# First stage of a four-stage kernel: input and first MLP products in three float32r parts, decay rows two chunks at a time

## The chip, the cores and the metric

One NeuronCore of one Trainium2 chip runs the whole program in one launch. The metric is device time in microseconds. Engines: TensorE (PE for its products, PEld for its weight loads), VectorE (DVE), ScalarE (ACT), GpSimd (POOL), and SyncE (SP), which issues most DMAs. Each works in its own program order and waits for the others by semaphores.

## The reference

Four layers on 4096 tokens (4 x 1024) of 256 numbers: a Mamba-like mixer with an MLP, a mixture of experts, an attention, a second mixture of experts. The change lies in the first:

```python
h = _layernorm(hidden_states, ln_w, ln_b)
zxbcdt = h @ in_proj_w.T
z, x, Bm, Cm, dt = jnp.split(zxbcdt, np.cumsum([D_INNER, D_XB, D_XB, D_INNER]).tolist(), axis=-1)
dt = jax.nn.softplus(dt + dt_bias)
# state = state * exp(dt*A) + dt * x B ; y = state C, step by step over the tokens, 8 heads
y = _ssd_scan(xh, dt, A, Bh, Ch) + Dp[None, None, :, None] * xh
yf = y.reshape(b, l, D_INNER) * jax.nn.silu(z)
yf = yf * jax.lax.rsqrt((yf * yf).mean(-1, keepdims=True) + EPS) * norm_w
mlp = jax.nn.gelu(h @ fc1_w.T + fc1_b, approximate=True) @ fc2_w.T + fc2_b
return yf @ out_proj_w.T + mlp + residual
```

The input product has 1416 columns as it is laid out (z 512, x and B and dt 392, C 512), the first MLP product 1024. Both sum over the 256 numbers of a token: two blocks of 128 (`KD = 2`).

## The kernel before

`mamba_stage` (one core, everything in SBUF) takes the tokens in 8 groups of 512 (`GROUPS`, `GROUP`), each of 4 chunks of 128 (`GT`, `P`). A group is one pass of each engine's body; TensorE and ScalarE loop over the groups in one loop, VectorE and GpSimd have the first and the last group written out. The other stages (`moe_layer`, `attention_stage`) follow behind an all-engine barrier.

TensorE's order is a list, `plan`: T (transposes of H, two units), X (4 units of 392 columns, one per chunk), B (2 units of 512 tokens), C (4), CUM (cumulative sums of the decays), Z (4), F1 (8, the first MLP product), then the chunk part: E, F2, GT and O units mixed with products that have banks of their own, and PAD. A unit writes one of two PSUM banks in turn, PP0 and PP1. `put` waits until the bank's last unit has been read, `take` is the reader's wait until it is full, `read` waits for a reader. X, B, C, Z and F1 go through `wide` (L711 in the profile): one matmul call for each of the two blocks k, in float32.

Around it, in a group:

- ScalarE turns each T bank into HT, with scale and bias (L633). It reads B1, C1, C3, Z (Silu, L647) and F1 (gelu, L650), then makes EXPS from CAT, and per chunk the decays EDEC (L661) and ECT.
- VectorE reads X into XB (L352), makes DTR, DT and DA (L365), reads B0, C0, C2 and CUM. From CUM's rows it makes LT, and from that LX (8 rows of decays per chunk) and LX2 (4) for all four chunks at once (L391). `norm_u` of the group before follows. Per chunk: `mlp` (sum into U, L409), `before` (W = EDEC * PG, L421), `carry` (Y1, STATE, G1; L432 first), `projected`. `norm_x`, `norm_h`, `write_h` prepare the next group's H; `moments_u` ends the group.
- GpSimd makes inverse deviations (L520, L522), XNB (L542), adds UN to X, and per chunk XDT, XEND, CTS (L574) and XSKIP.
- TensorE's `before(c)` multiplies ONESR by LX and adds the mask in bfloat16 into PL (L730, L732), SIDE by LX2 into E (L737), then F2 and PG. `outputs(c)` makes PST and PY (L768, L770). `turn` and `project` follow (L778, L711).

LX, LX2, SIDE, ONESR and LT are of type float32r, a float32 rounded on writing that TensorE multiplies in a cheaper form; their products are the only ones of this stage in that form. At the start, ahead of group 0, VectorE clears the upper half of LX and LX2 (L493, L494) and prepares the constants.

Of the kernel before, what the change touches and what calls it, by code (L numbers as in the profile page):

```python
# [4 lines left out]
F32 = mybir.dt.float32  # L5
F32R = mybir.dt.float32r
# [7 lines left out]
P = 128  # L14
# [89 lines left out]
def mamba_stage(nc, X, x_dram, w_in, ln_w, ln_b, dt_bias, a_log, d_skip, norm_w, w_out,  # L104
# [3 lines left out]
    with ExitStack() as ctx:  # L108
# [4 lines left out]
        WIN = sb("WIN", [P, KD, CEND])  # L113
        WF1 = sb("WF1", [P, KD, INTER])
# [9 lines left out]
        LX = sb("LX", [P, N32, P], F32R)  # L124
        LX2 = sb("LX2", [P, N32 // 2, P], F32R)
        ROWS = sb("ROWS", [P, N32])
        PAIRS = sb("PAIRS", [P, N32 // 2])
        SIDEF = sb("SIDEF", [P, P])
# [23 lines left out]
        HT = sb("HT", [P, KD, GROUP])  # L152
# [14 lines left out]
        EXPS = sb("EXPS", [P, 3, N32])  # L167
# [4 lines left out]
        W = [sb(f"W{n}", [P, HEADS, P]) for n in range(2)]  # L172
        CTS = [sb(f"CTS{n}", [P, HEADS // 2, P]) for n in range(2)]
# [6 lines left out]
        G1 = sb("G1", [P, D_INNER])  # L180
        SQ = sb("SQ", [P, D_INNER])
# [6 lines left out]
        UN = sb("UN", [P, GT, D])  # L188
# [10 lines left out]
        act_prep = sem("act_prep")  # L199
        x_in = sem("x_in")  # L200
# [69 lines left out]
        PREPARED = 16  # L270

# [3 lines left out]
        def _(sp):  # L275
# [6 lines left out]
            for dst, src in ((DSK[:, :], d_skip), (TRI[:, :], tri_d), (MASKF[:, :], mask_d),  # L282
                             (ROWS[:, :], rows_d), (PAIRS[:, :], pairs_d), (SIDEF[:, :], side_d),
# [13 lines left out]
        def _(v):  # L297
# [29 lines left out]
            def write_h(j):  # L327
                v.wait_ge(rstd, j * 2 + 2)
                for c in range(GT):
# [17 lines left out]
            def body(i, first, last):  # L347
# [39 lines left out]
                for c in range(GT):  # L387
                    n = 2 * N32
                    for out, row, k in ((LX, ROWS, HEADS), (LX2, PAIRS, HEADS // 2)):
                        at = slice(c * k, (c + 1) * k)  # L390
                        ins = V.tensor_tensor(  # L391
                            out[0:n, at, :],
                            LT[0:n, :].bitcast(F32).unsqueeze(1).to_broadcast([n, k, P]),
                            row[0:n, at].unsqueeze(2).to_broadcast([n, k, P]), ALU.mult)
                    ins.then_inc(lx_ready, 1)
                V.tensor_scalar(STATE[:, :, :], STATE[:, :, :],
# [15 lines left out]
                def before(c):  # L412
# [6 lines left out]
                    if c >= 2:  # L419
                        v.wait_ge(y_ready, i * GT + c - 1)  # L420
                    V.tensor_tensor(  # L421
# [39 lines left out]
                before(0)  # L461
                before(1)
                carry(0)
# [29 lines left out]
            V.memset(LX[64:, :, :].bitcast(F32), 0.0).then_inc(prep, 1)  # L493
            V.memset(LX2[64:, :, :].bitcast(F32), 0.0).then_inc(prep, 1)  # L494
# [5 lines left out]
            V.tensor_copy(SIDE[:, :], SIDEF[:, :]).then_inc(prep, 1)  # L500
# [14 lines left out]
        def _(g):  # L515
# [19 lines left out]
            def body(i, first, last):  # L535
                if not first:
                    g.wait_ge(u_stats, i * GT)
                    inverse_std(2, un_gps, i, u_rstd)
# [72 lines left out]
            input_std(0, 1)  # L611
            g.wait_ge(prep, PREPARED)
# [1816 lines left out]
```

## Time and profile before

| | |
|---|---|
| time, median of 3 runs | 2902.87 us (2902.73 to 2904.5) |
| profiled execution: its time, its span | 2900.36 us, 2898.6 us |
| mean granted TensorE clock | 0.914 |
| busy: PE, DVE, ACT, POOL | 2452.1, 1503.9, 1160.7, 764.6 us |
| first stage: groups 0 to 7, by their first transposes | 12.68 to about 777 us |

"Busy" counts records of work on an engine; TensorE's are pipelined and their ends are modelled, so one record's length is more than the step to the next. The step from record to record says how long a product occupies the engine. Times in rows are from the span's start. The granted clock is 1.00 for 2.4 GHz and 0.5 for 1.2 GHz.

### The profile page before, as it was taken

What the parts mean: (1) busy time and instruction counts of PE and PEld (TensorE: products, weight loads), DVE (VectorE), ACT (ScalarE), POOL (GpSimd) and SP (SyncE); (2) the same over time, 40 slices, a digit from 0 to 9 for tenths busy, and PEclk for the clock granted to TensorE, in tenths of its full rate; (3) what the DMA queues carried; (4) which work ended last, traced back from release to release, by engine and by line L of the source; (5) the groups of instructions that cost most, each with busy time, mean ns of one, the idle gap of its engine ahead of it and who ended that gap; (6) DMA issues with size and microseconds to landing.
All of it is one profiled execution on the core that took longest, in us unless ns stands there. A gap on an engine that the chain in (4) does not pass through costs nothing. (4 is left out here: it accounts for less than half of the span.)

```text
span 2898.6 us, 43136 instructions
## 1 busy us (share of the span) xinstructions
PE 2452.1 (85%) x13864; PEld 1462.2 (50%) x13889; DVE 1503.9 (52%) x3315; ACT 1160.7 (40%) x2406; POOL 764.6 (26%) x976
## 2 busy tenths in 40 slices
PE   7999999999798899803999999999996619999980
PEld 4676566655665577703543343433432615666650
DVE  4544354444443133374779989899841422222227
ACT  3333333333231111122458878888785201111112
POOL 2333233322426033313430030020303361121112
PEclk9999999999869999956999999999998559999995
DMA  3000000000033022233722231222100631111115
GB/s 123 1 0 0 0 0 0 0 0 0 27 110 102 16 86 87 88 117 100 152 89 36 34 45 25 45 38 32 24 2 4 239 105 44 47 44 45 45 44 174
DMA packets 94802, 157.06 MB, mean 54 GB/s; under 512 B 16728, under 2 KB 66232, under 8 KB 94264
## 3 DMA queue, kind: packets, MB, share of 16 engines
q1 hardware_dynamic: 81624, 119.76, 16.3%
q0 software_dynamic: 13056, 35.73, 3.2%
q8 instruction: 70, 1.15, 0.2%
q14 instruction: 52, 0.43, 0.1%
HBM read 98.49 MB, written 63.27 MB: 56 GB/s over the span
## 5 line engine op out<-in xcount | busy, mean ns | idle before, releaser
L2061 DVE TENSOR_REDUCE at_M<-at_MRING 128x1 f32<-128x512 f32 x1024 | 637.0, 685 | 103.3 <-PE at_MRING L2271 99.6
L2178 ACT ACTIVATE at_PB<-at_RING 128x512 f32<-128x512 f32 x1024 | 555.0, 597 | 100.9 <-PE at_RING L2283 74.4
L2299 PE MATMUL at_PO<-at_PB,at_VS 128*17 128x256 f32 x4096 | 321.7, 386 | 10.9 <-ACT at_OS L2185 10.9
L2283 PE MATMUL at_RING<-at_QS,at_KS 49*128 49x512 f32 x1024 | 276.7, 499 | 6.5 <-DMA at_QS<-shift_rows 6.5
L1430 ACT ACTIVATE ex_SG<-ex_PGA 128x176 f32<-128x176 f32 (+1 forms) x146 | 66.8, 457 | 529.5 <-PE ex_PGA L1480 529.5
L1453 DVE TENSOR_TENSOR ex_HH<-ex_SG,ex_PUP 128x176 f32<-128x176 f32 (+1 forms) x146 | 74.9, 513 | 364.8 <-PE ex_PUP L1480 364.8
L2271 PE MATMUL at_MRING<-at_KS,at_QS 48*128 48x512 f32 x1024 | 228.3, 413 | 22.1 <-DMA at_KS<-qk_rows 19.8
L1480 PE MATMUL ex_PGA<-moe_WU,ex_XT 128*128 x584 | 203.9, 472 | 17.8 <-issue 9.9
L2283 PEld LDWEIGHTS at_RING<-at_QS,at_KS 49*128 49x128 f32 x1024 | 111.1, 184 | 206.5 <-ACT at_PB L2178 163.2
L1520 PE MATMUL ex_PY<-moe_WD,ex_HT 128*128 (+1 forms) x864 | 211.2, 380 | 0.0
L1480 PE MATMUL ex_PUP<-moe_WU,ex_XT 128*128 x584 | 195.2, 457 | 0.0
L1993 POOL TENSOR_TENSOR at_FU<-at_FU,at_BO 128x256 f32<-128x256 f32 x32 | 23.1, 734 | 544.2 <-ACT at_FU L2163 544.2
L2299 PEld LDWEIGHTS at_PO<-at_PB,at_VS 128*17 128x17 f32 x4096 | 68.9, 95 | 193.2 <-ACT at_PB L2178 147.7
L1520 PEld LDWEIGHTS ex_PY<-moe_WD,ex_HT 128*128 128x128 f32 (+1 forms) x864 | 153.1, 190 | 15.2
L1418 POOL DMA_INDIRECT expert_rows<-ex_YO,ex_XG x144 | 142.2, 987 | 69.3 <-issue 69.3
L1003 POOL DMA_INDIRECT routed_rows<-moe_XN,rd_POS x128 | 125.7, 982 | 121.8 <-DVE rd_POS L1118 85.4
L1480 PEld LDWEIGHTS ex_PGA<-moe_WU,ex_XT 128*128 128x128 f32 x584 | 100.2, 193 | 87.3 <-issue 83.9
L1416 POOL TENSOR_TENSOR ex_PAUSE<-ex_PAUSE 128x1 f32<-128x1 f32 x144 | 26.6, 185 | 422.7 <-DVE ex_YO L1466 422.7
L2271 PEld LDWEIGHTS at_MRING<-at_KS,at_QS 48*128 48x128 f32 x1024 | 108.2, 189 | 44.7 <-DMA at_KS<-qk_rows 20.2
L661 ACT ACTIVATE mb_EDEC<-mb_PL,mb_NEGL 128x128 f32<-128x128 f32 x256 | 69.6, 383 | 128.7 <-PE mb_PL L732 110.9
L711 PE MATMUL mb_PP<-mb_WIN,mb_HT 128*128 128x392 f32 (+1 forms) x256 | 111.1, 591 | 11.4 <-ACT mb_HT L633 9.0
L711 PE MATMUL mb_PP<-mb_WF,mb_A 128*128 128x256 f32 x512 | 115.7, 379 | 0.0
(265 smaller groups left out, 4042.7 us busy)
## 6 DMA issues: line engine op xcount, KB each, us to landing
ex_XG<-routed_rows SPq DMA_DIRECT2D x160, 128.5 KB, 2.1
cb_GY<-expert_rows SPq DMA_DIRECT2D x32, 512.0 KB, 5.2
at_QS<-qk_rows SPq DMA_DIRECT2D x96, 128.0 KB, 4.7
at_KS<-qk_rows SPq DMA_DIRECT2D x96, 128.0 KB, 7.5
qk_rows<-at_HI SPq DMA_DIRECT2D x16, 512.0 KB
qk_rows<-at_LO SPq DMA_DIRECT2D x16, 512.0 KB
moe_WU<-in_up SPq DMA_DIRECT2D x8, 1024.0 KB
routed_rows<-in_spare SPq DMA_DIRECT2D x2, 2056.0 KB, 14.7
```

Source lines behind the costliest of these rows:

```text
L661: ins = A.activation(EDEC[:, h, :], PL[:, h * P:(h + 1) * P], ACT.Exp, bias=NEGL[:, n:n + 1])
L711: ins = T.matmul(out[:, 0:cols], lhsT_of(k), rhs_of(k), start=(k == 0), stop=(k == ks - 1))
L1003: g_.indirect_dma_start(out=xs, out_offset=bass.IndirectOffsetOnAxis(ap=POS[:, c, t:t + 1], axis=0), in_=XN[:, t // GT, t % GT, :], in_off ...
L1418: g.indirect_dma_start(out=ys, out_offset=bass.IndirectOffsetOnAxis(ap=XG[n][:, D:ROW].bitcast(U32), axis=0), in_=YO[n][:, :], in_offset=N ...
L1453: nc.vector.tensor_tensor(HH[m][:, :], SG[m][:, :], PUP[m][:, 0:hid], ALU.mult).then_inc(hh_ready, 1)
L1480: ins = nc.tensor.matmul(bank[m][:, 0:hid], XT[m][:, k, :], WU[:, e, k, at:at + hid], start=(k == 0), stop=(k == KD - 1))
L1520: ins = nc.tensor.matmul(PY[n % 2][:, 0:D], HT[n % 2][0:HP, c, :], WD[0:HP, here, c, :], start=(c == 0), stop=(c == HC - 1))
L2061: V.tensor_reduce(M2[q % 2][:, e, pair, qt, half:half + 1], MRING[u % NM][:, :], AX.X, ALU.max).then_inc(m_read, 1)
L2178: A.activation(PB[(2 * p + e) % PBUF][:, :], take("S", p, e)[:, :], ACT.Exp, scale=SCALE).then_inc(ring_read, 1)
L2271: T.matmul(mput("M", w, e)[:, :], QS[rows, 2 * quad + pair, qt * P:(qt + 1) * P], KS[rows, 2 * quad + pair, half * GROUP:(half + 1) * GROU ...
L2283: T.matmul(put("S", p, e)[:, :], KS[rows, 2 * quad + pair, kt * P:(kt + 1) * P], QS[rows, 2 * quad + pair, g * GROUP:(g + 1) * GROUP], sta ...
L2299: ins = T.matmul(PO[32 * j:32 * j + VW, cols], VS[b][:, kt, head * VW:(head + 1) * VW], PB[(4 * step + j) % PBUF][:, cols], start=(kt == 0 ...
```

## The change

The weights WIN and WF1 are split once, at the start: a rounded high part (WINH, WF1H, ScalarE) and the rounded rest (WINL by VectorE, in three column parts; WF1L by GpSimd). The transposed input is split in every group: ScalarE writes HTF (float32) and HTH (rounded), and GpSimd subtracts to HTL (rounded). Each float32 matmul of X, B, C, Z and F1 becomes three float32r matmuls into the same bank: high by high, high by low, low by high. For X and Z (`by_token`) the four products that don't need HTL stand first and a wait for `ht_low` stands ahead of the other two. LX and LX2 hold two chunks in place of four: spread(0) and spread(1) stand where all four stood, spread(2) behind before(0), spread(3) behind before(1), each waiting until the chunk two before has been used. Several tiles share memory now: HTF lies in W1, UN in H, SIDEF in G1, EXPS in CAT, and WIN and WF1 in the memory that WINL and the next tiles take; so `write_h` waits for `x_done` and W1's write for `ht_low`. ScalarE's first group is written out.

```diff
-        WIN = sb("WIN", [P, KD, CEND])
-        WF1 = sb("WF1", [P, KD, INTER])
+        with nc.sbuf_tensor("mb_WIN", [P, KD, CEND], F32) as WIN:
+            pass
+        WINL = sb("WINL", [P, KD, CEND], F32R)
+        with nc.sbuf_tensor("mb_WF1", [P, KD, INTER], F32) as WF1:
+            pass
+        WF1L = sb("WF1L", [P, KD, INTER], F32R)
+        WINH = sb("WINH", [P, KD, CEND], F32R)
+        WF1H = sb("WF1H", [P, KD, INTER], F32R)
         WF2 = sb("WF2", [P, FC1_TILES, D])
...
-        LX = sb("LX", [P, N32, P], F32R)
-        LX2 = sb("LX2", [P, N32 // 2, P], F32R)
+        LX = sb("LX", [P, 2, HEADS, P], F32R)
+        LX2 = sb("LX2", [P, 2, HEADS // 2, P], F32R)
         ROWS = sb("ROWS", [P, N32])
         PAIRS = sb("PAIRS", [P, N32 // 2])
-        SIDEF = sb("SIDEF", [P, P])
         SIDE = sb("SIDE", [P, P], F32R)
...
         H = sb("H", [P, GT, D])
-        HT = sb("HT", [P, KD, GROUP])
+        HTH = sb("HTH", [P, KD, GROUP], F32R)
+        HTL = sb("HTL", [P, KD, GROUP], F32R)
...
         CAT = sb("CAT", [P, 3, N32])
-        EXPS = sb("EXPS", [P, 3, N32])
+        EXPS = CAT
         NEGL = sb("NEGL", [P, N32])
...
         W = [sb(f"W{n}", [P, HEADS, P]) for n in range(2)]
+        HTF = W[1][:, :, :].rearrange("p h t -> p (h t)").rearrange("p (k x) -> p k x", k=KD)
         CTS = [sb(f"CTS{n}", [P, HEADS // 2, P]) for n in range(2)]
...
         G1 = sb("G1", [P, D_INNER])
+        SIDEF = G1[:, 0:P]
         SQ = sb("SQ", [P, D_INNER])
...
         U = sb("U", [P, GT, D])
-        UN = sb("UN", [P, GT, D])
+        UN = H
...
         act_prep = sem("act_prep")
+        win_high = sem("win_high")
+        win_low = sem("win_low")
+        wf1_high = sem("wf1_high")
+        wf1_low = sem("wf1_low")
+        ht_low = sem("ht_low")
         x_in = sem("x_in")
...
         PREPARED = 16
+        WIN_PARTS = (slice(CX, CC), slice(CC, CEND), slice(CZ, CX))
+        X_PART, C_PART, Z_PART = 1, 2, 3
...
             for dst, src in ((DSK[:, :], d_skip), (TRI[:, :], tri_d), (MASKF[:, :], mask_d),
-                             (ROWS[:, :], rows_d), (PAIRS[:, :], pairs_d), (SIDEF[:, :], side_d),
+                             (ROWS[:, :], rows_d), (PAIRS[:, :], pairs_d), (SIDEF, side_d),
                              (KEEP[:, :], keep_d),
...
                 v.wait_ge(rstd, j * 2 + 2)
+                wait(v, x_done, (j - 1) * GT)
                 for c in range(GT):
...
                 v.wait_ge(lt_ready, i + 1)
-                for c in range(GT):
+                def spread(c):
                     n = 2 * N32
+                    if c >= 2:
+                        v.wait_ge(pp_full, i * UNITS + seat["E", c - 2] + 1)
                     for out, row, k in ((LX, ROWS, HEADS), (LX2, PAIRS, HEADS // 2)):
...
                         ins = V.tensor_tensor(
-                            out[0:n, at, :],
+                            out[0:n, c % 2, :, :],
                             LT[0:n, :].bitcast(F32).unsqueeze(1).to_broadcast([n, k, P]),
...
                     ins.then_inc(lx_ready, 1)
+                spread(0)
+                spread(1)
                 V.tensor_scalar(STATE[:, :, :], STATE[:, :, :],
...
                         v.wait_ge(y_ready, i * GT + c - 1)
+                    if c == 1:
+                        v.wait_ge(ht_low, i * KD + KD)
                     V.tensor_tensor(
...
                 before(0)
+                spread(2)
                 before(1)
+                spread(3)
                 carry(0)
...
             write_h(0)
-            V.memset(LX[64:, :, :].bitcast(F32), 0.0).then_inc(prep, 1)
-            V.memset(LX2[64:, :, :].bitcast(F32), 0.0).then_inc(prep, 1)
+            for n, cols in enumerate(WIN_PARTS):
+                v.wait_ge(win_high, n + 1)
+                V.tensor_tensor(WINL[:, :, cols], WIN[:, :, cols], WINH[:, :, cols].bitcast(F32),
+                                ALU.subtract).then_inc(win_low, 1)
+            V.memset(LX[64:, :, :, :].bitcast(F32), 0.0).then_inc(prep, 1)
+            V.memset(LX2[64:, :, :, :].bitcast(F32), 0.0).then_inc(prep, 1)
             v.wait_ge(act_prep, 1)
...
             V.tensor_copy(IDENTB[:, :], IDENT[:, :]).then_inc(prep, 1)
-            V.tensor_copy(SIDE[:, :], SIDEF[:, :]).then_inc(prep, 1)
+            V.tensor_copy(SIDE[:, :], SIDEF).then_inc(prep, 1)
             V.tensor_copy(ONESR[:, :], ONES[:, :]).then_inc(prep, 1)
...
             def body(i, first, last):
+                for k in range(KD):
+                    read(g, i, "T", k)
+                    G.tensor_tensor(HTL[:, k, :], HTF[:, k, :], HTH[:, k, :].bitcast(F32),
+                                    ALU.subtract).then_inc(ht_low, 1)
                 if not first:
...
             input_std(0, 1)
+            g.wait_ge(c_rest, C_REST)
+            g.wait_ge(wf1_high, 1)
+            G.tensor_tensor(WF1L[:, :, :], WF1[:, :, :], WF1H[:, :, :].bitcast(F32), ALU.subtract
+                            ).then_inc(wf1_low, 1)
             g.wait_ge(prep, PREPARED)
-            g.wait_ge(c_rest, C_REST)
             body(0, True, False)
...
             A.activation(AH[:, :], AH[:, :], ACT.Exp).then_inc(act_prep, 1)
-            with a.Fori(0, GROUPS) as i:
+            for cols in WIN_PARTS:
+                A.activation(WINH[:, :, cols], WIN[:, :, cols], ACT.Copy).then_inc(win_high, 1)
+            def body(i, first):
                 link = chain_of(a, scal, i * 2)
...
                     bank, done = take(a, i, "T", k)
-                    A.activation(HT[:, k, :], bank[:, :], ACT.Identity, bias=LNB[:, k:k + 1],
+                    A.activation(HTF[:, k, :], bank[:, :], ACT.Identity, bias=LNB[:, k:k + 1],
+                                 scale=LNW[:, k:k + 1])
+                    A.activation(HTH[:, k, :], bank[:, :], ACT.Identity, bias=LNB[:, k:k + 1],
                                  scale=LNW[:, k:k + 1]).then_inc(done, 1)
+                if first:
+                    a.wait_ge(c_rest, C_REST)
+                    A.activation(WF1H[:, :, :], WF1[:, :, :], ACT.Copy).then_inc(wf1_high, 1)
                 a.wait_ge(prep, PREPARED)
...
                 square_and_turn(3)
+            body(0, True)
+            with a.Fori(1, GROUPS) as i:
+                body(i, False)
             a.wait_ge(ssq_done, GROUPS * GT)
...
-                        h = c * HEADS + half * GT
-                        T.matmul(bank, ONESR[:, :], LX[:, h:h + GT, :], start=True, stop=False,
-                                 skip_group_check=True)
+                        h = half * GT
+                        T.matmul(bank, ONESR[:, :], LX[:, c % 2, h:h + GT, :], start=True,
+                                 stop=False, skip_group_check=True)
                         ins = T.matmul(bank, IDENTB[:, :], MASKB[:, :], start=False, stop=True,
...
                     out = put("E", c)
-                    m = c * HEADS // 2
-                    T.matmul(out[:, :], SIDE[:, :], LX2[:, m:m + HEADS // 2, :], start=True,
+                    T.matmul(out[:, :], SIDE[:, :], LX2[:, c % 2, :, :], start=True,
                              stop=True).then_inc(pp_full, 1)
...
                 def by_token(kind, at, cols):
+                    w = slice(at, at + cols)
                     for c in range(GT):
-                        wide((kind, c), lambda k: HT[:, k, c * P:(c + 1) * P],
-                             lambda k: WIN[:, k, at:at + cols], KD, cols)
+                        t = slice(c * P, (c + 1) * P)
+                        out = put(kind, c)
+                        for k in range(KD):
+                            T.matmul(out[:, 0:cols], HTH[:, k, t], WINH[:, k, w],
+                                     start=(k == 0), stop=False)
+                            T.matmul(out[:, 0:cols], HTH[:, k, t], WINL[:, k, w],
+                                     start=False, stop=False)
+                        pe.wait_ge(ht_low, i * KD + KD)
+                        for k in range(KD):
+                            ins = T.matmul(out[:, 0:cols], HTL[:, k, t], WINH[:, k, w],
+                                           start=False, stop=(k == KD - 1))
+                        ins.then_inc(pp_full, 1)
+                def by_column(name, high, low, at):
+                    w = slice(at, at + P)
+                    out = put(*name)
+                    for k in range(KD):
+                        T.matmul(out[:, :], high[:, k, w], HTH[:, k, :], start=(k == 0),
+                                 stop=False)
+                        T.matmul(out[:, :], high[:, k, w], HTL[:, k, :], start=False,
+                                 stop=False)
+                        ins = T.matmul(out[:, :], low[:, k, w], HTH[:, k, :], start=False,
+                                       stop=(k == KD - 1))
+                    ins.then_inc(pp_full, 1)
+                pe.wait_ge(win_low, X_PART)
                 by_token("X", CX, XBD)
+                pe.wait_ge(win_low, C_PART)
                 for name, col in ([(("B", k), CB + k * P) for k in range(KV)] +
                                   [(("C", m), CC + m * P) for m in range(HEADS // 2)]):
-                    wide(name, lambda k: WIN[:, k, col:col + P], lambda k: HT[:, k, :], KD,
-                         GROUP)
+                    by_column(name, WINH, WINL, col)
...
                          stop=True).then_inc(pp_full, 1)
+                pe.wait_ge(win_low, Z_PART)
                 by_token("Z", CZ, D_INNER)
-                pe.wait_ge(c_rest, C_REST)
+                pe.wait_ge(wf1_low, 1)
                 for m in range(FC1_TILES):
-                    wide(("F1", m), lambda k: WF1[:, k, m * P:(m + 1) * P],
-                         lambda k: HT[:, k, :], KD, GROUP)
+                    by_column(("F1", m), WF1H, WF1L, m * P)
                 before(0)
...
                 outputs(0)
```

## Rows read from the trace of the kernel before

**Rows 1.** The page, part 1: busy time, share, instructions.

```profile
PE 2452.1 (85%) x13864; PEld 1462.2 (50%) x13889; DVE 1503.9 (52%) x3315; ACT 1160.7 (40%) x2406; POOL 764.6 (26%) x976
```

**Rows 2.** Busy time by stretch: groups 1 and 4; granted clock third from the end.

```profile
112.77:207.75 94.98, 90.51 (x408) 61.41 (x412) 44.38 (x98) 32.71 (x73) 31.12 (x43) 0.98 0.00 0
...
398.07:491.54 93.47, 89.01 (x408) 60.31 (x411) 44.31 (x98) 32.72 (x73) 31.14 (x43) 1.00 0.00 0
```

**Rows 3.** TensorE's waits, 112 to 760 us: sum, times, longest.

```profile
PE mb_PP L711 <- ACT mb_HT L633: 8.0, 7, 1.1
```

**Rows 4.** Groups of TensorE's instructions by form, 0 to 1000 us: busy, mean ns.

```profile
L711 PE MATMUL mb_PP<-mb_HT,mb_WF 128*128 128x512 f32 x256 | 111.2, 592 | 0.0
...
L711 PE MATMUL mb_PP<-mb_HT,mb_WIN 128*128 128x512 f32 x192 | 83.7, 592 | 0.0
...
L711 PE MATMUL mb_PP<-mb_WIN,mb_HT 128*128 128x512 f32 x128 | 57.1, 599 | 0.0
```

**Rows 5.** Weight loads in time order, in F1: start, length, idle before.

```profile
49.39 0.19 PEld L711 LDWEIGHTS mb_PP<-mb_HT,mb_WF 128*128 128x128 f32 x1 [0.24 <-issue]
```

**Rows 6.** TensorE in time order, end of a chunk's PL and E: start, length.

```profile
64.95 0.39 PE L732 MATMUL mb_PL<-mb_MASKB,mb_IDENTB 128*128 128x512 bf16 x1
...
65.41 0.39 PE L732 MATMUL mb_PL<-mb_MASKB,mb_IDENTB 128*128 128x512 bf16 x1
65.45 0.58 PE L737 MATMUL mb_PP<-mb_LX,mb_SIDE 128*128 128x512 f32 x1
65.86 0.38 PE L711 MATMUL mb_PP<-mb_WF,mb_A 128*128 128x256 f32 x1
```

**Rows 7.** TensorE in time order, stretches of groups 0, 1 and 2.

```profile
22.77 2.98 PE L711 MATMUL mb_PP<-mb_WIN,mb_HT 128*128 128x392 f32 x4 [2.49 <-DVE mb_XB L352]
...
59.99 3.62 PE L711 MATMUL mb_PP<-mb_WF,mb_A 128*128 128x256 f32 x16
...
71.83 0.39 PE L768 MATMUL mb_PY<-mb_XDT,mb_W 128*128 128x64 f32 x2
72.05 0.39 PE L770 MATMUL mb_PY<-mb_STATE,mb_CTS 128*128 128x64 f32 x2
...
115.02 5.51 PE L711 MATMUL mb_PP<-mb_WIN,mb_HT 128*128 128x392 f32 x16 [1.15 <-ACT mb_HT L633]
...
203.63 3.47 PE L711 MATMUL mb_PP<-mb_WOUT,mb_G1T 128*128 128x256 f32 x8 [1.24 <-DVE mb_U L457]
```

**Rows 8.** ScalarE in time order, groups 0 and 1.

```profile
14.17 1.63 ACT L633 ACTIVATE mb_HT<-mb_PP,mb_LNB,mb_LNW 128x512 f32<-128x512 f32 x2 [4.08 <-PE mb_PP L790]
...
113.48 1.45 ACT L633 ACTIVATE mb_HT<-mb_PP,mb_LNB,mb_LNW 128x512 f32<-128x512 f32 x2 [4.04 <-PE mb_PP L790]
...
139.30 1.28 ACT L650 ACT_TABLE_LOAD   x1
```

**Rows 9.** GpSimd in time order, groups 0 and 1.

```profile
22.24 2.35 POOL L542 TENSOR_TENSOR mb_XNB<-mb_XN,mb_BF 128x1024 f32<-128x1024 f32 x1 [10.06 <-DVE mb_WOUT L504]
...
63.95 1.28 POOL L574 TENSOR_TENSOR mb_CTS<-mb_CT,mb_ECT 128x512 f32<-128x512 f32 x1 [1.45 <-ACT mb_ECT L667]
...
114.64 0.20 POOL L520 TENSOR_TENSOR mb_VE<-mb_MV,mb_EPSC 128x4 f32<-128x4 f32 x1 [4.83 <-DVE mb_MV L308]
```

**Rows 10.** VectorE in time order, groups 0 and 1.

```profile
14.51 3.47 DVE L493 MEMSET mb_LX<- 64x4096 f32 x1 [0.91 <-issue]
...
123.75 0.29 DVE L365 TENSOR_TENSOR mb_DA<-mb_DT,mb_NEGA 128x32 f32<-128x32 f32 x2
...
132.94 1.21 DVE L391 TENSOR_TENSOR mb_LX<-mb_LT,mb_ROWS 64x1024 fp32r<-64x1024 f32 x1
134.08 0.68 DVE L391 TENSOR_TENSOR mb_LX<-mb_LT,mb_PAIRS 64x512 fp32r<-64x512 f32 x1
...
162.90 0.43 DVE L409 TENSOR_TENSOR mb_U<-mb_PP,mb_XNB 128x256 f32<-128x256 f32 x1 [3.51 <-PE mb_PP L711]
...
168.60 0.69 DVE L432 TENSOR_TENSOR mb_Y<-mb_PY,mb_XSKIP 128x512 f32<-128x512 f32 x1 [3.33 <-PE mb_PY L770]
```

## The prediction

> **What bounds the kernel now.** I read the page first, then the busy time cut at each group's first transpose, then TensorE's waits, then single stretches. TensorE is busy 85% of the span, no other engine much over half [rows 1]. That is an average over several stages, and the change touches only the first, which ends near 777 us of the span. There each of the groups 1 to 6 takes 93.5 or about 95.1 us, TensorE being busy 89 to 91 of it and VectorE 44, ScalarE 33, GpSimd 31 [rows 2]. TensorE works in the order of the code, so this stage is as long as TensorE's work plus its waits, and one of the waits lies just where the change works: 1.1 us per group until ScalarE has written HT [rows 3]. A microsecond less of TensorE's work is a microsecond less of time, until something that feeds it becomes late. The later stages start behind a barrier and are not edited: they move as a block.
>
> **A. The product calls: float32 against three rounded parts.** All come from `wide`, now `by_token` and `by_column`. Per group: 8 calls of 392 columns (X), and 36 of 512 columns: 4 for B, 8 for C, 8 for Z, 16 for F1. The records count two passes for each float32 call: 256 for F1 are 8 groups x 16 calls x 2, and 192 for B and C and 128 for Z likewise [rows 4]. A weight load in F1 follows the one before by 0.24 + 0.19 = 0.43 us [rows 5], so a call is 0.86 us. For X, 16 passes take 5.51 us with the last one's 0.58: (5.51 - 0.58) / 15 = 0.329, a call 0.66 [rows 7].
>
> A rounded call (float32r) is one record. The stage already has some, in LX and LX2, but only next to bfloat16 ones. From 64.95 to 65.41 us there are one bfloat16 and one rounded product of 512 columns, and from 65.41 to 65.86 again: 0.455 us a pair [rows 6]. A float32 pass of 256 columns takes 0.216 us, (3.62 - 0.38) / 15 [rows 7], half of a 512-column pass; a rounded product that streams each column in half a float32 pass's time would take the same 0.216 for 512. Taking that for the bfloat16 one leaves at most 0.24 for the rounded one. Bounds: 0.216 and 0.24. I take 0.22, since the float32 row shows a weight load of the same kind hidden behind a product of just that length, and because the rounded records' own 0.58 us [rows 6] would not fit twice in such a pair. So three cost 0.66, against 0.86: 0.20 x 36 = 7.2 us per group. For 392 columns the rate gives 0.165, and the bound above is 0.216, if weight loads set the pace. The 64-column passes stand 0.11 apart, each with its load [rows 7], so a load's pace is below 0.165; I take 0.18, three for 0.54, a gain of 0.12 x 8 = 1.0. Together **8.2 us per group**.
>
> What speaks against it is the number of weight loads: three per call for two before. A load's record lasts 0.19 [rows 5] and a product would take 0.22; if the loads were not hidden, 0.11 would come on top of each. The Trainium skill ("TensorE: Matmul & The Clock Gate", Part 3, on what overlaps) says that a weight load overlaps products under way only when they use different row groups. By that rule, with its P/1.2 ns for a load (an estimate of 107 ns, from its section on LDWEIGHTS), the change would lose time. The trace disagrees already for float32: 256 columns with a load each at 0.216 leave no room.
>
> **B. Rounding of the transposed input.** ScalarE writes HTF and HTH for each of two halves, where it wrote HT once; two took 1.45 us [rows 8], so four take 2.9. TensorE waits for all of it: **+1.45 us per group**, straight on the path. The order, HTF ahead of HTH, makes the plain copy count in full.
>
> **C. The low part.** GpSimd subtracts 512 columns twice. The nearest row is CTS, 512 columns from SBUF, 1.28 us [rows 9]. The first half runs under ScalarE's second one; the second starts when ScalarE ends and takes 1.3 with its signals 1.4. TensorE has four passes of X's first tile meanwhile (4 x 0.18) and then waits for `ht_low`: **+0.65**. GpSimd is free then: it had idled 4.83 us when it began its next work at 114.64 [rows 9], and what is now behind the subtraction (the inverse deviation of U, XNB) is wanted by VectorE only after LX, some 10 us on.
>
> **D. The evacuations.** A PP bank must be read within one unit. A unit falls from 1.72 to 1.32 (X: 1.32 to about 1.1), a read takes 0.6 to 0.7 plus 0.3 of signals; that fits. Between Z and F1 ScalarE loads a table, 1.28 us [rows 8]: Z's last read 0.8 after its bank is full, the load 1.3, the first gelu 0.7 gives 2.8 behind, where F1's third unit wants the bank at 2.6: **+0.3**. The chain from X to `da_ready` ends at 124.04 [rows 10], 3.5 us behind X's last product at 120.5 [rows 7], and still fits behind B and C, 6 x 1.32 = 7.9.
>
> **E. The spreads.** LX for chunks 2 and 3 (1.21 + 0.68 = 1.9 us each [rows 10]) moves from under Z and F1 into the chunk loop. On VectorE's queue behind spread(2) stand the sum for chunk 1 and its W, behind spread(3) stands carry(0). Before those VectorE idles 3.51 and 3.33 us [rows 10]. What hides both is TensorE's F2 and its PY products; the wait for E of chunk c-2 was over long before. Cost 0, also if GpSimd's work beside it slows a spread by a third (2.6). With that cover gone it would be 3.8 per group. What TensorE wants, `lx_ready` for chunk 2, comes 7 us before it gets there.
>
> **F. The clock.** Eight 256-column passes take 7 x 0.216 + 0.38 = 1.9 us at full clock. At the boundary into group 2 they take 3.47, right after a wait of 1.24 us in which the engine did nothing [rows 7]: half clock, 1.2 in place of 2.4 GHz. This is the whole difference between the 93.5 and the 95.1 us of the groups; of groups 1 to 6, one had a granted clock of 1.00 and five less [rows 2]. The change adds 2.1 us of idleness just there. I expect a half-clock stretch at every boundary and a second one at about half of them. One costs 1.6, so **+1.1 per group**. The same page of the Trainium skill ("HAM oscillation") holds that pauses between bursts send the clock back to half; that speaks against this change, and the row at 203.63 agrees.
>
> **G. Group 0.** The weights' rounding comes in. ScalarE rounds WIN ahead of the transposes, while it waited. VectorE subtracts 2832 columns at 1.2 us per 1024 [rows 10], 3.3 us, and saves half of the 3.47 of LX's memset [rows 10] and half of LX2's, which is half as large: 2.6, so it is about even. But GpSimd now makes WF1's low part first: ScalarE ends the transposes' reads near 14.17 + 2 x 1.63 = 17.4 [rows 8], rounds 2048 columns until 20, GpSimd takes 2 x 2.35 [rows 9] until 25, then HTL until 27.7. TensorE waits with X's first tile until then; before, it began X's third tile at 22.77, 4 passes in 2.98 us [rows 7], and was through with the fourth near 27. From 27.7 it has 20 passes, in part at half clock: X ends near 34, 7 us late, and B to F1 give back 7.2 - 0.3. Group 0: **-1 us, a small loss**. GpSimd's cost at that size stands in no row; 3 us either way.
>
> **Sum.** Groups 1 to 7: 8.2 - 1.45 - 0.65 - 0.3 - 1.1 = 4.7, x 7 = 33; less 1 in group 0: 32 us. The profiled execution's own time, 2900.4 (span 2898.6), would be 2868; the runs' median is 2.5 above it, so 2902.9 - 32 = **2871 us**.
>
> **Rivals.**
> 1. Forecast as above, 2858 to 2886: 0.62.
> 2. Everything hides: 0.216 per pass, X at 0.165, clock as before, no table wait. 36 x 0.21 + 8 x 0.165 = 8.9, less 2.1 = 6.8 x 8 = 54, 2849. For it: the float32 pace. Against: the pairs' 0.455 over 0.432. 0.10.
> 3. Passes at 0.24, or two half-clock stretches at each boundary. The first takes 0.02 x 108 = 2.2 more per group (17 us), the second 2.1 more (15): 2886 to 2889, both about 2903. For it: [rows 6], and the longer idleness. 0.15.
> 4. Slower: each rounded product waits for its own weight load. 0.216 + 0.11 = 0.325, a call 0.975: -4.1 per group, X 3 x 0.275 for 0.66: -1.3, with the waits of 2.4 some 7.8 x 8 = 62 us: 2965. The point from which it decides is where 132 passes equal what they replace less 3.5 us of waits and clock, near 0.255 us a pass. Against it: both pairs of [rows 6] are below. This is what the page's rule on overlap would do. 0.07.
> 5. The rounded product runs at the pace of a float32 pass, 0.43: 36 x 0.43 + 8 x 0.33 + 2.4 = 20.5 per group, 3067. Its record's length speaks for it, the pair's 0.455 against. 0.02.
> 6. No change by some cancelling, such as GpSimd's subtraction at twice its row while VectorE is busy beside it, with rival 3: about 2900. 0.04.
>
> A change of 0.2% (5.8 us) is about what a measurement of this kernel can tell from none. Faster: cases 1, 2 and nearly all of 3, 0.85. Same: 6 and a corner of 3, 0.05. Slower: 4, 5 and a corner, 0.10. The range reaches from case 2 through case 3 short of both its halves: 2850 to 2896, leaving out some 0.18.
>
> **What would show it.** Weight loads in F1 0.22 apart with three in place of two, so F1 in 10.5 us; TensorE waiting some 2.6 us for HTH and 0.6 for HTL; VectorE's idle time ahead of chunk 1's sum at 1.6 in place of 3.5, and TensorE not waiting for LX; groups of 88 to 91 us; group 0's first CUM about as late as before or later. The forecast fails if a pass is over 0.25, if the clock stays low into Z, or if GpSimd needs 2 us and more for each half.

## The result, and the profile after

The changed kernel takes 2883.57 us (median of 6 runs, 2876.76 to 2886.9), the one before 2899.43 (6 runs): ratio 0.9952, 95% interval 0.9929 to 0.9975, or 15.9 us less. Forecast were 32 less. The time lies in the range and the direction held, but the gain is only half of the one forecast. The profiled execution takes 2877.17 us (span 2875.4, mean clock 0.908), 23.2 below that of before.

The first stage, from the first record at 0.23 us to the last of this stage, shrank from 784.2 to 766.8 us: **17.4**. (Before, it ends at 784.5 us of the span and not near 777, as the prediction and the table ahead of it have it.) The other 5.8 between the two profiles lie in stages that nobody edited; over the thirteen profiles of this case the attention stage, whose code is the same in all, took 919.6 to 932.1 us. So the stage lengths are the sharper measure below, and the forecast sum of 32 has to be held against 17.4.

Page, part 1, of the kernel after: TensorE has 352 more products and is busy 41 us less [rows 1].

```profile
PE 2410.8 (84%) x14216; PEld 1539.6 (54%) x14241; DVE 1516.4 (53%) x3318; ACT 1173.8 (41%) x2426; POOL 801.2 (28%) x993
```

Busy time by stretch, groups 2 and 3 of after (length, then PE, PEld, DVE, ACT, POOL; the granted clock third from the end):

```profile
208.55:300.75 92.20, 86.37 (x452) 71.57 (x456) 45.44 (x98) 33.91 (x75) 35.04 (x45) 0.94 0.00 0
300.75:392.75 92.00, 85.81 (x452) 70.78 (x456) 45.42 (x98) 33.91 (x75) 35.09 (x45) 0.96 0.00 0
```

Beside [rows 2]: 92.0 to 92.2 where one half-clock stretch or none gave 93.5 to 95.0, at a clock that fell from 0.98 or 1.00 to 0.94 or 0.96. TensorE's waits of after, 116 to 760 us (sum, times, longest), answering to [rows 3]:

```profile
PE mb_PP L847 <- ACT mb_HTH L674: 17.4, 7, 2.5
PE mb_PP L824 <- DVE mb_G L471: 8.8, 7, 1.3
...
PE mb_PP L836 <- DVE mb_U L480: 3.9, 7, 0.6
...
PE mb_PP L853 <- POOL mb_HTL L567: 0.7, 2, 0.4
```

The boundary into group 3, TensorE in time order (start, length, operation, idle time before):

```profile
294.76 0.66 PE L824 MATMUL mb_PP<-mb_IDENT,mb_G 128*128 128x128 f32 x4 [1.26 <-DVE mb_G L471]
296.66 3.44 PE L758 MATMUL mb_PP<-mb_WOUT,mb_G1T 128*128 128x256 f32 x8 [1.24 <-DVE mb_U L480]
...
300.75 1.15 PE L836 MATMUL mb_PP<-mb_IDENT,mb_H 128*128 128x128 f32 x8 [0.55 <-DVE mb_U L480]
304.38 0.42 PE L847 MATMUL mb_PP<-mb_WINH,mb_HTH 128*128 128x392 f32 x1 [2.48 <-ACT mb_HTH L674]
...
304.82 0.34 PE L847 MATMUL mb_PP<-mb_WINH,mb_HTH 128*128 128x392 f32 x1
305.00 0.34 PE L849 MATMUL mb_PP<-mb_WINL,mb_HTH 128*128 128x392 f32 x1
305.70 0.63 PE L853 MATMUL mb_PP<-mb_WINH,mb_HTL 128*128 128x392 f32 x2 [0.36 <-POOL mb_HTL L567]
...
307.86 0.53 PE L847 MATMUL mb_PP<-mb_WINH,mb_HTH 128*128 128x392 f32 x1
308.18 0.53 PE L849 MATMUL mb_PP<-mb_WINL,mb_HTH 128*128 128x392 f32 x1
```

Four waits stand within 10 us. At 296.66 the eight products take 3.44 us, where [rows 7] and the full clock give 1.9; X's passes are 0.18 apart from 304.82, and 0.32 from 307.86. So each of the seven boundaries has two half-clock stretches (here 296 to 300 and 306.5 to 309.9), 14 in all; at five of them the second is longer than here, which is the group clock of 0.94 beside 0.96. Of the seven boundaries before, two had two such stretches, two had one and three had none. And C's products in group 3 (`by_column`), one every 0.23 to 0.24 us:

```profile
316.52 0.39 PE L861 MATMUL mb_PP<-mb_HTH,mb_WINH 128*128 128x512 f32 x1
316.75 0.39 PE L863 MATMUL mb_PP<-mb_HTL,mb_WINH 128*128 128x512 f32 x1
316.98 0.40 PE L865 MATMUL mb_PP<-mb_HTH,mb_WINL 128*128 128x512 f32 x1
317.22 0.39 PE L861 MATMUL mb_PP<-mb_HTH,mb_WINH 128*128 128x512 f32 x1
```

ScalarE and GpSimd at that boundary, beside [rows 8] and [rows 9]:

```profile
301.50 0.78 ACT L672 ACTIVATE mb_W<-mb_PP,mb_LNB,mb_LNW 128x512 f32<-128x512 f32 x1 [5.45 <-PE mb_PP L836]
302.18 0.77 ACT L674 ACTIVATE mb_HTH<-mb_PP,mb_LNB,mb_LNW 128x512 fp32r<-128x512 f32 x1
...
303.02 2.62 POOL L567 TENSOR_TENSOR mb_HTL<-mb_W,mb_HTH 128x512 fp32r<-128x512 f32 x2 [6.61 <-ACT mb_HTH L674]
```

Where the 17.4 us come from, by the starts of each group's first transposes: group 0 lengthened from 100.09 to 103.68 (**+3.6**); groups 1 to 6 shortened from 94.83 to 92.15 in the mean, **-2.68 each**; the last one shortened by **4.9**. 3.6 - 16.1 - 4.9 = -17.4.

### The profile page after: what moved, and what is told of

Read it like the earlier page. It is cut to its first block and busy times, and to the rows that moved or that the text cites. A ratio compares the mean times of both kernels' runs of the same rounds, so it can differ in the third digit from the quotient of the medians.

```text
span 2875.4 us, 43898 instructions
## 1 busy us (share of the span) xinstructions
PE 2410.8 (84%) x14216; PEld 1539.6 (54%) x14241; DVE 1516.4 (53%) x3318; ACT 1173.8 (41%) x2426; POOL 801.2 (28%) x993
## 5 line engine op out<-in xcount | busy, mean ns | idle before, releaser
L2369 PE MATMUL at_PO<-at_PB,at_VS 128*17 128x256 f32 x4096 | 322.4, 387 | 10.5 <-ACT at_OS L2255 10.4
L1550 PEld LDWEIGHTS ex_PUP<-moe_WU,ex_XT 128*128 128x128 f32 x584 | 94.7, 192 | 36.2 <-issue 36.2
```

Of the source, the lines that this page charges most:

```text
L1550: ins = nc.tensor.matmul(bank[m][:, 0:hid], XT[m][:, k, :], WU[:, e, k, at:at + hid], start=(k == 0), stop=(k == KD - 1))
L2369: ins = T.matmul(PO[32 * j:32 * j + VW, cols], VS[b][:, kt, head * VW:(head + 1) * VW], PB[(4 * step + j) % PBUF][:, cols], start=(kt == 0 ...
```

## The experiments

Two theories stood against each other on where the missing 15 us went: the prices of single steps (a dearer pass, a dearer group 0), or the clock, which gave back part of what TensorE's shorter work had won. The rivals were costs that the forecast set at nothing (the spreads) or a pace set by weight loads.

**1. The spreads alone**, in the kernel before:

```diff
-                for c in range(GT):
+                def spread(c):
+                    if c >= 2:
+                        v.wait_ge(pp_full, i * UNITS + seat["E", c - 2] + 1)
...
+                spread(0)
+                spread(1)
...
                 before(0)
+                spread(2)
                 before(1)
+                spread(3)
```

> The kernel before with the decay rows alone changed (two chunks at a time, the other two made in the chunk loop). Theory (the spreads lie under TensorE's F2 and PY products): chunk part of groups 2, 3 and 4 at 53.6 us as before, where no stretch of half clock falls in it, and groups 93.5 or 95.1 us: ratio 1.000. Rival (they cost part of the loss): each of the 1.9 us that isn't covered adds to the chunk part, up to 3.8 us per group, 30 us in all.

Measured: ratio 0.9993 (0.9972 to 1.0013), 2897.85 us. VectorE in time order:

```profile
252.23 1.50 DVE L394 TENSOR_TENSOR mb_LX<-mb_LT,mb_ROWS 64x1024 fp32r<-64x1024 f32 x1
253.66 1.09 DVE L394 TENSOR_TENSOR mb_LX<-mb_LT,mb_PAIRS 64x512 fp32r<-64x512 f32 x1
255.81 0.42 DVE L414 TENSOR_TENSOR mb_U<-mb_PP,mb_XNB 128x256 f32<-128x256 f32 x1 [1.06 <-PE mb_PP L718]
```

A spread now takes 2.6 us in place of 1.9, and VectorE's idle time ahead of chunk 1's sum fell from 3.51 to 1.06; the chunk part of a group at full clock is 53.6 us as before. The cost is zero. (The profiled execution's first stage is even 5.9 us shorter, 778.3: 1.1 of it in group 0, and the other groups had fewer half-clock stretches. The median of ten runs shows no such gain.) Group 0's X takes 8.25 us in place of 11.08: with half of LX to clear, VectorE is free earlier. The changed kernel doesn't see that gain, because something else is late there (next).

**2. GpSimd's order in group 0**: HTL ahead of WF1's low part, in the kernel after.

```diff
             def body(i, first, last):
-                for k in range(KD):
...
+                if not first:
+                    low_part(i)
...
+            low_part(0)
+            g.wait_ge(prep, PREPARED)
             g.wait_ge(c_rest, C_REST)
             g.wait_ge(wf1_high, 1)
             G.tensor_tensor(WF1L
```

> The changed kernel with GpSimd's order at the start changed: the low part of group 0's HT first, WF1's low part behind it and behind VectorE's preparations. Theory (group 0 loses its time because WF1's subtraction of 4.6 us stands ahead of HTL and holds up VectorE's scaling of WOUT, 5.4 us for 1.1): TensorE waits for HTL at 28.9 us no longer, X of group 0 ends near 27 in place of 34.6, the first stage is 7 to 8 us shorter and the groups 1 to 7 stay at 92.2. Rival (the rest of the start, the rounding of WIN above all, sets it): under 2 us.

Measured: ratio 0.991 (0.988 to 0.9939), 2874.89 us; group 0 takes 94.42 us for 103.68, the stage 757.5 (-9.3). In the kernel after TensorE waited 10.21 us (PE), since GpSimd came to HTL at 26.34 only, behind WF1L and VectorE's scaling of WOUT (POOL, DVE):

```profile
20.89 5.37 DVE L533 TENSOR_SCALAR mb_WOUT<-mb_WOUT,mb_NORMW 128x256 f32<-128x256 f32 x4
20.97 4.62 POOL L647 TENSOR_TENSOR mb_WF1L<-mb_WF,mb_WF1H 128x2048 fp32r<-128x2048 f32 x1 [8.82 <-ACT mb_WF1H L678]
26.34 2.48 POOL L567 TENSOR_TENSOR mb_HTL<-mb_W,mb_HTH 128x512 fp32r<-128x512 f32 x2 [0.75 <-DVE mb_WOUT L533]
28.88 1.02 PE L853 MATMUL mb_PP<-mb_WINH,mb_HTL 128*128 128x392 f32 x2 [10.21 <-POOL mb_HTL L567]
```

With the new order the same four scalings take 1.13 us, as WF1L starts behind them:

```profile
20.71 1.13 DVE L533 TENSOR_SCALAR mb_WOUT<-mb_WOUT,mb_NORMW 128x256 f32<-128x256 f32 x4
21.92 4.64 POOL L653 TENSOR_TENSOR mb_WF1L<-mb_WF,mb_WF1H 128x2048 fp32r<-128x2048 f32 x1 [3.02 <-DVE mb_WOUT L533]
```

**3. F1 in halves of 256 columns**, in the kernel after: is the pace set by columns, or by the three weight loads?

```diff
-                    by_column(("F1", m), WF1H, WF1L, m * P)
+                    for x in range(2):
+                        q = slice(x * 256, (x + 1) * 256)
+                        for k in range(KD):
+                            T.matmul(out[:, q], WF1H[:, k, w], HTH[:, k, q], ...
```

> The changed kernel with each product of F1 in two halves of 256 columns (96 passes per group for 48). A rounded pass of 512 columns was seen to take 0.232 us, one of 392 0.178: 9% over a step of 1/2.4 ns per column. Theory (the stream of a rounded product itself is 9% slower): 256 columns take 0.116 and F1 stays near 11.3 us. Rival (a fixed cost of 0.016 to 0.019 per pass, or the weight load of 0.19 sets a floor): 0.125 and F1 12.0, or with the floor of a load's 0.19, 18.

Measured (one run, 2877.43 us): F1 takes 11.6 us for 11.26. TensorE in time order:

```profile
324.07 0.28 PE L895 MATMUL mb_PP<-mb_HTL,mb_WF1H 128*128 128x256 f32 x1
324.19 0.28 PE L897 MATMUL mb_PP<-mb_HTH,mb_WF1L 128*128 128x256 f32 x1
324.30 0.28 PE L893 MATMUL mb_PP<-mb_HTH,mb_WF1H 128*128 128x256 f32 x1
324.42 0.28 PE L895 MATMUL mb_PP<-mb_HTL,mb_WF1H 128*128 128x256 f32 x1
```

96 passes at 0.121, against 48 at 0.235: twice as many weight loads, 3% more time. The columns set the pace in the main, and a load's 0.19 is no floor. But 0.121 lies halfway between the theory's 0.116 and the 0.125 of a fixed cost, so a few ns of each product may be fixed.

**4. The clock held up**, in the kernel after: four products of 512 columns per group that nobody reads, two behind the transposes, one ahead of the last `turn` and one ahead of the last `project`.

```diff
+                for _ in range(2):
+                    T.matmul(PL[:, 0:GROUP], IDENT[:, :], H[:, 0:2, :], start=True, stop=True,
+                             skip_group_check=True)
                 read(pe, i, "T", 0)
...
+                def idle_product():
+                    pe.wait_ge(decay_done, i * GT + GT)
+                    T.matmul(PL[:, 0:GROUP], IDENT[:, :], WF2[:, 0:2, :], start=True, stop=True,
+                             skip_group_check=True)
```

> The changed kernel with four float32 products of 512 columns per group added that nobody reads: two while TensorE waits for HTH, one ahead of the last turn, one ahead of the last projection. Theory (half-clock stretches at the boundary cost about 3 us per group, as the change's longer waits bring them): granted clock near 1.00 in the first stage, groups of 89 to 90.5 us in place of 92.2, first stage 12 to 20 us shorter, less what the added products overrun. Rival (the clock costs little, since the engine would wait anyway): groups of 92 to 93.

Measured: ratio 0.9848 (0.9821 to 0.9875), 2855.9 us, the stage 741.7 (-25.1). A group by stretch, and its boundary on TensorE:

```profile
292.08:380.88 88.80, 86.01 (x460) 69.30 (x464) 45.47 (x98) 33.97 (x75) 35.12 (x45) 1.00 0.00 0
```

```profile
289.47 1.97 PE L758 MATMUL mb_PP<-mb_WOUT,mb_G1T 128*128 128x256 f32 x8 [0.38 <-DVE mb_U L480]
...
293.03 1.88 PE L849 MATMUL mb_PL<-mb_H,mb_IDENT 128*128 128x512 f32 x4
295.68 0.42 PE L859 MATMUL mb_PP<-mb_WINH,mb_HTH 128*128 128x392 f32 x1 [0.77 <-issue]
```

The eight products are back to 1.97 us, X's first pass comes 3.6 us behind the transposes (292.08, 295.68) as in the changed kernel (300.75, 304.38), and a group takes 88.80 us at a clock of 1.00; the stage gains more than the 12 to 20 us expected. More work on the bounding engine, laid where it waited anyway, made the kernel some 28 us faster than the changed one.

**5. The same in the kernel before**, with three such products (one behind the transposes).

> The kernel before with three float32 products of 512 columns per group that nobody reads: one while TensorE waits for HT, one ahead of the last turn, one ahead of the last projection. Theory (the clock took 1.6 us from most groups of the kernel before and about 3.4 from each of the changed one): all groups at 93.5 us, first stage 8 to 11 us shorter; beside the changed kernel with such products (88.8) the parts then gain 4.7 us per group. Rival (the products help in some other way than by the clock): groups under 93.

Measured: ratio 0.997 (0.9955 to 0.9985), 2890.13 us, the stage 771.1 (-13.1).

```profile
298.18:391.62 93.44, 91.60 (x414) 61.26 (x418) 44.30 (x98) 32.68 (x73) 31.09 (x43) 1.00 0.00 0
```

The rival is out: the one group of the unedited kernel at full clock takes 93.47 us [rows 2], the groups here 93.44, so the products do nothing here but hold the clock. So the clock took 94.83 - 93.44 = 1.39 us per group before and 92.15 - 88.80 = 3.35 after: 1.96 more, where +1.1 was forecast. With the clock held in both, the change is worth 771.1 - 741.7 = 29.4 us in the stage, not 17.4.

**6. The price of a rounded pass by itself**: behind F1, eight bfloat16 products of 512 columns, eight float32r ones with fresh weights, eight float32r ones that all use ONESR.

```diff
+                for n in range(8):
+                    T.matmul(PL[:, 0:GROUP], IDENTB[:, :], MASKB[:, :], ...
+                for n in range(8):
+                    T.matmul(PL[:, 0:GROUP], WF1H[:, 0, n * P:(n + 1) * P], HTH[:, 0, :], ...
+                for n in range(8):
+                    T.matmul(PL[:, 0:GROUP], ONESR[:, :], HTH[:, 0, :], ...
```

> The changed kernel with 24 products of 512 columns added behind F1 that nobody reads: 8 of bfloat16, 8 of float32r with a fresh weight tile each, 8 of float32r that load ONESR each time. Theory (a float32r product streams 9% slower than one column per step of 2.4 GHz, whatever its weights): 0.216, 0.232, 0.232 us each. Rival (something in F1 slows it, such as the banks or the other engines): all three 0.216. The state of the chunks is late by 5.4 us per group.

Measured (one run; 2924.59 us with the extra work). TensorE in time order:

```profile
254.05 1.67 PE L891 MATMUL mb_PL<-mb_MASKB,mb_IDENTB 128*128 128x512 bf16 x7
255.37 2.21 PE L894 MATMUL mb_PL<-mb_HTH,mb_WF1H 128*128 128x512 f32 x8
257.42 2.03 PE L897 MATMUL mb_PL<-mb_HTH,mb_ONESR 128*128 128x512 f32 x8
```

bfloat16: (1.67 - 0.38) / 6 = 0.215, and 0.216 from start to start. float32r: 0.233 from start to start in the mean, (2.03 - 0.40) / 7 with the same weights and the same with fresh ones. The record that begins at 255.37 is the first float32r one, 0.58 long, and stands only 0.03 us behind the last bfloat16 one; the others are 0.39 to 0.40 long. VectorE was idle here, ScalarE and GpSimd had a little work, and the bfloat16 products in the same place kept to their 0.216. It is the form itself that streams 7 to 8% slower.

**7. HT's three parts over two engines**: ScalarE writes HTH while VectorE writes HTF, then VectorE subtracts HTL; the moments of U move behind X; GpSimd clears LX and makes WF1L late.

```diff
+                take(v, i, "T", 1)
+                full(1, ht_full)
+                v.wait_ge(ht_full, i + 1)
+                v.wait_ge(ht_high, i + 1)
+                full(0, pp_read[0])
...
-                    A.activation(HTF[:, k, :], bank[:, :], ACT.Identity, ...
+                    if k == 1:
+                        a.wait_ge(ht_full, i + 1)
                     A.activation(HTH[:, k, :], bank[:, :], ACT.Identity, ...
```

> The changed kernel with the float32 copy of HT and both low parts made by VectorE while ScalarE writes the high parts, each on the other's bank; U's moments moved behind X; at the start WF1's low part behind VectorE's preparations and LX cleared by GpSimd. Theory (ScalarE's second pair of writes costs 1.35 us and GpSimd's subtraction 0.5, on the path): TensorE waits for HTH 1.8 us in place of 2.5, X's first tile waits little more, groups of about 91, and group 0 some 9 us shorter as in the run with GpSimd's order changed. Rival (VectorE, later with X's reads, gives it back): 92 and over.

Measured: ratio 0.9845 (0.9824 to 0.9867), 2856.0 us, the stage 738.4. A group by stretch, then its boundary on ScalarE, VectorE and TensorE:

```profile
377.53:465.66 88.13, 82.63 (x452) 68.02 (x456) 48.17 (x101) 32.73 (x73) 32.62 (x43) 1.00 0.00 0
```

```profile
378.27 0.78 ACT L693 ACTIVATE mb_HTH<-mb_PP,mb_LNB,mb_LNW 128x512 fp32r<-128x512 f32 x1 [3.96 <-PE mb_PP L855]
378.70 1.66 DVE L367 TENSOR_SCALAR mb_W<-mb_PP,mb_LNW,mb_LNB 128x512 f32<-128x512 f32 x2 [1.29 <-PE mb_PP L855]
380.51 0.42 PE L866 MATMUL mb_PP<-mb_WINH,mb_HTH 128*128 128x392 f32 x1 [1.84 <-DVE mb_W L367]
```

This wait fell from 2.48 to 1.84, and the groups from 92.2 to 88.1 to 89.1: much more than 0.6, and below the 91 expected. The clock mostly stayed up: two of the groups 1 to 6 have none of the half-clock stretches and four have one. These two take 88.1 us, 0.7 less than in 4, which is the shorter wait; the rest is the clock, the same result as in 4 by another road. Whether the shorter wait or the moved moments kept the clock up was not tried apart. Group 0, with the order of 2 in it, takes 97.3 us for 103.7.

**8. Both together, 7 and 4's products** (three of them).

> The same with three unread float32 products of 512 columns at the boundary. Theory (the clock's part adds to the split's): all groups at full clock, 87.5 to 88.5 us, time 2843 to 2850. Rival (with shorter waits the three products are too long and stand on the path): 89 and over.

Measured: ratio 0.9831 (0.9812 to 0.985), 2852.4 us, the stage 732.4, groups of 88.05 as expected; the time is 2 us over the 2843 to 2850 expected. Only 6 us below 7 in the stage: they take the same loss away.

**9. The changed kernel once more**, unedited.

> The changed kernel once more, beside its variants. Theory: first stage 764 to 767 us, the groups 1 to 6 near 92.2, ratio 0.993 to 0.997. If the size of its first result was of that chip alone, 0.99 or 0.998 and over.

Measured: ratio 0.9954 (0.9937 to 0.997), 2884.01 us, the stage 764.6. Its group 1 had only one half-clock stretch, behind its first transposes:

```profile
116.65:206.13 89.48, 83.63 (x452) 69.19 (x455) 45.53 (x98) 33.95 (x75) 35.10 (x45) 0.98 0.00 0
```

It took 89.48 us, the others of the groups 1 to 6, at 0.94 or 0.96, 92.0 to 92.3. So the clock's price shows in the unedited kernel too. The small gain came again, and 1 is outside the interval again.

**10. The edits of 2 and 4 together.**

> The changed kernel with GpSimd's order at the start (9.3 us shorter alone) and the four unread products (25 us shorter alone). Theory (the two costs are apart): first stage 731 to 734 us, groups of 88.8. Rival (they share a part, such as the half-clock stretches of group 0): 737 and over.

Measured: ratio 0.9825 (0.9807 to 0.9843), 2847.75 us, the stage 735.1 (expected 731 to 734).

```profile
285.46:374.25 88.79, 86.01 (x460) 69.30 (x464) 45.47 (x98) 33.97 (x75) 35.12 (x45) 1.00 0.00 0
```

The two gains add up nearly in full (9.3 + 25.1 = 34.4; measured 766.8 - 735.1 = 31.7). The 2.7 between them are in group 0: the products alone had shortened it by 2.0 us and beside the new order lengthen it by 0.7, so a small part is shared, between the theory and the rival. This is the fastest version by its median, with 8 and 11 inside its interval: 1.75% below the kernel before, where the change alone gave 0.5%.

**11. On top of 8, the high products of the first two tiles ahead of the first HTL products**, to cover that wait.

```diff
+                    first_two = [highs(0), highs(1)]
+                    lows(0, first_two[0])
+                    lows(1, first_two[1])
+                    for c in range(2, GT):
+                        lows(c, highs(c))
```

> The split kernel with unread products, and the high products of X's first two tiles both ahead of the first low one. Theory (TensorE still waits 0.28 us for HTL in X's first tile): groups 87.8 in place of 88.1, some 2 us in all. Rival (the added wait moves to the banks): no change.

Measured: ratio 0.9838 (0.9818 to 0.9857), 2848.42 us; groups of 88.6 for 88.05, the stage 736.5 for 732.4. No gain: `by_token` makes Z too, which went from 5.64 to 6.14 us per group, the size of the loss. That its readers start later because two banks now fill side by side would explain it, but was not tried by itself.

## Why the forecast was half wrong

The direction, the list of steps and the bound (TensorE's own order) were right. The size was not: 17.4 us in the stage for 32. Term by term, per group 1 to 7, the forecast's 4.7 against (16.1 + 4.9) / 7 = 3.0; and group 0.

- **A, the price of a pass: the step that failed.** Forecast "I take 0.22", between the bounds 0.216 and 0.24. Measured 0.232 for 512 columns: F1 with 11.26 us instead of 10.5; for X 0.178, near the 0.18 taken. 36 x 3 x 0.012 = 1.3 us per group, some 9 of the stage's 14.6 us of error and the largest term. The pair of [rows 6] already held it: 0.455 less a bfloat16 product's 0.216 leaves 0.239, nearer to the measured 0.232 than 0.22 was. The forecast argued the row's own remainder down, by analogy with another form; the 0.58 us that it held against 0.24 are the length of a record that begins early, as run 6 shows, and say nothing of the step. Run 3 shows that it isn't the number of loads and run 6 that it isn't fresh weights and that bfloat16 in the same place is free of it.
- **F, the clock.** Forecast +1.1 per group: a half-clock stretch at every boundary and a second one at half of them. Measured +1.96: the second comes at all seven, and at five of them it lasts longer. This is 0.9 per group, 5 to 6 us. The rule named there (the Trainium skill, "TensorE: Matmul & The Clock Gate", "HAM oscillation") is that pauses between bursts bring the clock back to half. The rows agree, with half clock from 296.2 us, behind waits of 1.26 and 1.24 us; runs 4 and 5 show it from the other side, with 25.1 and 13.1 us of the stage won by unread products at the waits.
- **G, group 0.** Forecast -1, measured -3.6 (GpSimd 3 either way was allowed). WF1's low part takes 4.62 us, close to the 2 x 2.35 forecast, but VectorE's scaling of WOUT beside it took 5.37 for 1.13, and GpSimd's `prep` waited for that; so HTL came at 28.9 and not 27.7. The Trainium skill ("SBUF — State Buffer", "Who interferes with whom") describes this as a lock on a port pair that VectorE and GpSimd share, under which the later instruction stands still until the other's is done. The rows agree: 5.37 with WF1L's 4.62 beside it, 1.13 without; one of the four scalings, begun 0.19 us behind WF1L, lasts 4.58 and ends 0.15 behind it. Run 2 shows the whole price of the order, 9.3 us; the forecast had seen that HTL stands behind WF1L and asked only whether it is lost, not what another order would give.
- **B, C, D.** HTH's wait grew by 1.33 us (1.45 forecast). HTL is late in the two groups where X starts at full clock (the waits' row has 0.36; by the steps 305.70 stands for 305.00 + 0.18, so 0.52), and not at all in the others, whose first four passes run at half clock (0.65 forecast for all). A table load between Z and F1 costs about 0.1 (0.3). Together they were set some 0.5 too high, which hid part of A's error.
- **E, the spreads**: zero, as forecast (run 1), and slowed to 2.6 us as allowed. The idle time left ahead of chunk 1's sum was 1.05 for the 1.6 forecast.
- The weight loads (**rival 4**) are hidden: F1's passes are 0.23 apart with a load each, 0.12 apart at 256 columns. By the rule on overlap (the Trainium skill, "TensorE: Matmul & The Clock Gate", Part 3: a load overlaps products under way only where the row groups differ) the change would lose time; the two steps of this point disagree with it.

At full clock the terms give 6.9 - 1.33 - 0.5 - 0.1 = 5.0 per group, and runs 4 and 5 differ by 93.44 - 88.80 = 4.64; the 0.3 between them stay open. **Rival 3** ("passes at 0.24, or two half-clock stretches at each boundary") was nearest to the truth: a part of each half came, some 9 and 5 to 6 us, and its gain of 14 to 17 us holds the measured 15.9. It had 0.15; as [rows 6] spoke for the one half and the longer idleness for the other, that was too little.

## What to carry to other kernels

Where a row gives the sum of two prices and one is known, the rest is the other's price: don't argue it down by analogy, above all where it is multiplied by a hundred. When TensorE's work is cut and the waits around it stay or grow, count the clock as a term of its own, and ask whether products that nobody reads, laid into these waits, keep it up; here four a group were worth more than the change. Work moved to a start-up phase deserves its own timeline: who waits for what on each queue, and which engine works beside which.

## What the runs showed of the hardware

- A float32r product of 512 columns takes 0.232 to 0.233 us, a bfloat16 one 0.216, a float32 one 0.86 in two passes of 0.43. For 392 and 256 columns float32r takes 0.178 and 0.118 to 0.121: 0.45 to 0.47 ns per column, with at most a few ns per product.
- Weight loads of 128 x 128 in float32r, record length 0.19 us, are hidden behind products only 0.12 us apart.
- VectorE's scaling of 4 x 256 columns took 1.13 us alone and 5.37 beside a GpSimd subtraction of 2048 columns.
- Products whose results are thrown away shorten the kernel if they fill waits: TensorE's granted clock over a group rose from 0.94 or 0.96 to 1.00 and the group shortened from 92.2 to 88.8 us.
